# Normalizations of a four-layer gated cross-attention kernel: when GpSimd splits the weights, how normalized tiles are signalled, and how often statistics are taken

## The edit

Four things are done. First, in each normalization that has weights to split beside it, GpSimd waits for VectorE's normalized tiles (`rows_done`) before it begins to split. Second, VectorE writes five tiles and ScalarE three, each tile has its own signal, and TensorE begins to transpose when the first is there; where the unrounded transpose is kept too (`XF`, without gamma), its copy is made after `XTh` and `XTl`. Third, the double normalization of layer 2 takes statistics once: the mean of the normalized rows is zero and their variance is v/(v+eps), from which a second Newton sequence gives the second factor. Fourth, the output normalization of layer 2 becomes two scalar_tensor_tensor passes by tile instead of a tensor_scalar by tile and two tensor_tensor passes over all tiles; its DMA loads and memsets no longer wait for it.

```diff
@@ norm_stats
+            newton(dve, chain, v, y, w)
+            if twice:
+                u, r2 = var2[0:rows, 0:tiles], rstd2[0:rows, 0:tiles]
+                chain.step(dve.tensor_tensor(w, y, y, ALU.mult))
+                chain.step(dve.tensor_tensor(w, w, mv[0:rows, 0:tiles, 1], ALU.mult))
+                chain.step(dve.tensor_scalar(u, w, EPS, None, ALU.add))
+                newton(dve, chain, u, r2, w)
+                chain.step(dve.tensor_tensor(y, y, r2, ALU.mult))
...
+        def newton(dve, chain, v, y, w):
+
             chain.step(dve.tensor_scalar(y.bitcast(I32), v.bitcast(I32), -0.5, RSQRT_SEED, ALU.mult, ALU.add))
             chain.settle()
             for _ in range(NEWTON):
...
@@ ln_stage, VectorE
-                norm_stats(dve, chain, lambda t: X[:, t, :], TT)
-                apply_norm(dve, chain, X)
-                if gamma is not None:
-                    chain.settle()
-                    dve.wait_ge(applied, 1)
-                    norm_stats(dve, chain, lambda t: XN[:, t, :], TT)
-                    apply_norm(dve, chain, XN)
+                norm_stats(dve, chain, lambda t: X[:, t, :], TT, twice=twice)
+                for t in range(DT):
+                    dve.tensor_scalar(XN[:, t, :], X[:, t, :], rstd[:, t:t + 1], nmr[:, t:t + 1],
+                                      ALU.mult, ALU.add).then_inc(rows, 1)
@@ ln_stage, TensorE
-                pe.wait_ge(chain_of, steps)
                 for q, (c, h) in enumerate(LQ):
-                    if q == DC:
-                        pe.wait_ge(applied, rounds)
                     for i in range(4):
+                        t = 4 * h + i
+                        if c == 0:
+                            if t < DT:
+                                pe.wait_ge(rows, t + 1)
+                            else:
+                                pe.wait_ge(applied, t - DT + 1)
@@ ln_stage, ScalarE
+                    act.activation(XTh[:, c, cols], src_, ACT.Copy).then_inc(hi, 1)
+                    if XF is not None and gamma is None and q:
+                        full_copy(act, q - 1)
...
+            def full_copy(act, q):
+                c, h = LQ[q]
+                act.wait_ge(lo, q + 1)
+                act.activation(XF[:, c, h * HALF:(h + 1) * HALF], BANKS[q], ACT.Copy).then_inc(full, 1)
@@ GpSimd, ahead of the splits beside ln0x, ln3x, ln1x, ln2x, ln1f, ln2f and ln3f
+                pool.wait_ge(rows_done[before], DT)
                 for g in range(EARLY):
                     split_group(pool, g)
...
+                pool.wait_ge(rows_done[ln], DT)
                 split_qk(pool, 0)
                 split_v(pool, 0)
...
+            pool.wait_ge(rows_done["ln1f"], DT)
             pool.wait_ge(gw_in, 16)
...
+            pool.wait_ge(rows_done["ln2f"], DT)
             pool.wait_ge(kw_in, 48)
...
+            pool.wait_ge(rows_done["ln3f"], DT)
             pool.wait_ge(ew_in, 16 * DC)
@@ output normalization of layer 2
-            norm_stats(dve, chain, lambda t: Y2[:, t, :], TT)
+            norm_stats(dve, chain, lambda t: Y2[:, t, :], TT, shift=False)
             for t in range(TT):
-                ins = dve.tensor_scalar(Y2[:, t, :], Y2[:, t, :], rstd[:, t:t + 1], nmr[:, t:t + 1], ALU.mult, ALU.add)
+                ins = dve.scalar_tensor_tensor(Y2[:, t, :], Y2[:, t, :], mv[:, t, 0:1], rowb[:, GO, :],
+                                               ALU.subtract, ALU.mult)
             chain.step(ins)
             chain.settle()
-            all_rows = [P, TT, D]
-            chain.step(dve.tensor_tensor(Y2[:], Y2[:], rowb[:, GO, :].unsqueeze(1).broadcast_to(all_rows), ALU.mult))
-            chain.step(dve.tensor_tensor(X[:], X[:], Y2[:], ALU.add))
-            dve.drain().then_inc(out2_done, 1)
+            for t in range(TT):
+                ins = dve.scalar_tensor_tensor(X[:, t, :], Y2[:, t, :], rstd[:, t:t + 1], X[:, t, :],
+                                               ALU.mult, ALU.add)
```

More of the change, by code:

```diff
@@ L122, in flamingo_kernel @@
         nmr = sb("nmr", [P, TT])
+        var2 = sb("var2", [P, TT])
+        rstd2 = sb("rstd2", [P, TT])
         gl = sb("gl", [P, DC, 4])
@@ L286, in dve_consts, with norm_stats @@
                                   ALU.mult).then_inc(omm_set, 1)
-        def norm_stats(dve, chain, src, tiles, rows=P):
+        def norm_stats(dve, chain, src, tiles, rows=P, twice=False, shift=True):
             for t in range(tiles):
@@ L301, in norm_stats @@
             chain.settle()
+            newton(dve, chain, v, y, w)
+            if twice:
+                u, r2 = var2[0:rows, 0:tiles], rstd2[0:rows, 0:tiles]
+                chain.step(dve.tensor_tensor(w, y, y, ALU.mult))
+                chain.settle()
+                chain.step(dve.tensor_tensor(w, w, mv[0:rows, 0:tiles, 1], ALU.mult))
+                chain.settle()
+                chain.step(dve.tensor_scalar(u, w, EPS, None, ALU.add))
+                chain.settle()
+                newton(dve, chain, u, r2, w)
+                chain.step(dve.tensor_tensor(y, y, r2, ALU.mult))
+                chain.settle()
+            if shift:
+                chain.step(dve.scalar_tensor_tensor(nmr[0:rows, 0:tiles], mv[0:rows, 0:tiles, 0], -1.0, y,
+                                                    ALU.mult, ALU.mult))
+                chain.settle()
+        def newton(dve, chain, v, y, w):
             chain.step(dve.tensor_scalar(y.bitcast(I32), v.bitcast(I32), -0.5, RSQRT_SEED, ALU.mult, ALU.add))
@@ L310, in norm_stats @@
                 chain.settle()
-            chain.step(dve.scalar_tensor_tensor(nmr[0:rows, 0:tiles], mv[0:rows, 0:tiles, 0], -1.0, y,
-                                                ALU.mult, ALU.mult))
-            chain.settle()
         ln_done = {}
         QUADS = [(c, h) for c in range(DC) for h in range(NHALF)]
[L317 to L324, removed]
+        TWICE_STEPS = STAT_STEPS + 4 + 3 * NEWTON + 1
+        DT = 5
+        rows_done = {}
+        ln_full = {}
         def ln_stage(name, feature_major=True, XF=None, gamma=None):
-            steps = LN_STEPS * (2 if gamma is not None else 1)
+            twice = gamma is not None
+            steps = TWICE_STEPS if twice else STAT_STEPS
+            LQ = [(c, h) for h in range(NHALF) for c in range(DC)]
             chain_of = signal(name + "_steps")
+            rows = signal(name + "_rows")
             applied = signal(name + "_applied")
-            rounds = 2 if gamma is not None else 1
-            LQ = [(c, h) for h in range(NHALF) for c in range(DC)]
             ps = signal(name + "_transposed")
@@ L338, in ln_stage @@
             ln_done[name] = lo
+            rows_done[name] = rows
+            ln_full[name] = full
             @part(dve_parts, name)
@@ L352, in _, with apply_others @@
                         cols = slice(h * HALF, (h + 1) * HALF)
+                        src_ = BANKS[q] if gamma is None else XF[:, c, cols]
                         dve.wait_ge(hi, q + 1)
[L354 to L364, removed]
+                        dve.tensor_tensor(XTl[:, c, cols], src_, XTh[:, c, cols].bitcast(F32), ALU.subtract
+                                          ).then_inc(lo, 1)
+            def apply_others(act):
+                act.wait_ge(chain_of, steps)
+                for t in range(DT, TT):
+                    act.activation(XN[:, t, :], X[:, t, :], ACT.Identity, scale=rstd[:, t:t + 1],
+                                   bias=nmr[:, t:t + 1]).then_inc(applied, 1)
             if not feature_major:
-                part(act_parts, name)(lambda act, b: apply_other_half(act))
+                part(act_parts, name)(lambda act, b: apply_others(act))
                 return
@@ L371, in _ @@
             def _(pe, b):
-                pe.wait_ge(chain_of, steps)
                 for q, (c, h) in enumerate(LQ):
-                    if q == DC:
-                        pe.wait_ge(applied, rounds)
                     for i in range(4):
+                        t = 4 * h + i
[4 more added lines that the diff above has]
+                                pe.wait_ge(applied, t - DT + 1)
                         ins = pe.transpose(BANKS[q][:, i * P:(i + 1) * P],
-                                           XN[:, 4 * h + i, c * P:(c + 1) * P], ident[:])
+                                           XN[:, t, c * P:(c + 1) * P], ident[:])
                     ins.then_inc(ps, 1)
@@ L382, in _ @@
             def _(act, b):
-                apply_other_half(act)
+                apply_others(act)
                 for q, (c, h) in enumerate(LQ):
@@ L386, in _ @@
                     act.wait_ge(ps, q + 1)
[L387 to L395, removed]
-                        act.wait_ge(full, q + 1)
-                        src = XF[:, c, cols]
-                    act.activation(XTh[:, c, cols], src, ACT.Copy).then_inc(hi, 1)
+                    src_ = BANKS[q]
+                    if gamma is not None:
+                        src_ = XF[:, c, cols]
```

(32 more changed lines are left out.)

## The program it belongs to

```python
def _layernorm(x, axis=-1, eps=1e-05):
    m = jnp.mean(x, axis=axis, keepdims=True)
    v = jnp.var(x, axis=axis, keepdims=True)
    return (x - m) / jnp.sqrt(v + eps)

x = x + tanh(g_xattn[0]) * L0_xattn(_layernorm(x), ctx, ...)
x = x + tanh(g_ffn[0])   * L0_ffn(_layernorm(x), ...)
# the same for layers 1, 2 and 3; in layer 2 the attention normalizes its input again,
# and normalizes its output:
#   ln = layer_norm(latents, g_l, b_l)      # latents = _layernorm(x)
#   return layer_norm(out, g_o, b_o)        # out @ Wout
```

## The kernel as it stood

| | |
|---|---|
| time, median of 3 runs (lowest to highest) | 3106.89 us (3106.32 to 3107.22) |
| the profiled execution: time, span | 3108.29 us, 3106.5 us |
| mean granted TensorE clock, share of full speed | 0.883 |
| PE, DVE, ACT, POOL busy | 78%, 58%, 34%, 49% |
| chain that ended last: PE, DVE, ACT, issue, POOL | 69%, 20%, 5%, 3%, 1% |

### One profiled run, no edit

How to read it: one execution, slowest core, us unless ns; L and a number is a source line. 1 busy time by engine, 2 the same in 40 slices (tenths; PEclk the granted TensorE clock), 3 DMA queues, 4 the chain that set the end, 5 groups by cost and what they waited for, 6 DMA issues and landing times.

```text
span 3106.5 us, 38732 instructions
## 1 busy us (share of the span) xinstructions
PE 2421.0 (78%) x14610; PEld 1710.8 (55%) x14610; DVE 1815.1 (58%) x2932; ACT 1056.8 (34%) x1642; POOL 1536.8 (49%) x912
## 2 busy tenths in 40 slices
PE   1674899697899999457747659987968999994575
PEld 1662555486555555257547435546855555553564
DVE  5477555556555555556655674546565555547566
ACT  1122344122344444333512224431223444443334
POOL 2432678321487887315034136872226788781340
PEclk9687999799899999779857789997989999996788
DMA  3000000210000000001020010002100000000020
GB/s 98 22 1 26 13 2 3 82 30 18 21 3 13 9 5 3 11 11 40 12 84 2 1 31 8 4 1 82 41 15 13 9 11 6 3 3 11 11 51 29
DMA packets 101270, 64.88 MB, mean 21 GB/s; under 512 B 21113, under 2 KB 100320, under 8 KB 100832
## 3 DMA queue, kind: packets, MB, share of 16 engines
q1 hardware_dynamic: 101088, 62.47, 7.1%
HBM read 60.36 MB, written 2.10 MB: 20 GB/s over the span
## 4 chain that ended last, share of the span: by engine, by line
PE 69%; DVE 20%; ACT 5%; issue 3%; POOL 1%; DMA 1%; SPq 1%; PEldq 0%; ACTq 0%; DVEq 0%; POOLq 0%
PE PA L1375 13%; PE PA L1360 7%; PE PB L1360 7%; PE PTV L1325 4%; PE PA L228 4%; PE PTV L228 4%; PE PTV L229 4%; PE PTV L230 4%; PE PA L229 4%; PE PA L230 4%; PE PB L228 3%; DVE neg_max_parts L1743 2%; PE PB L230 2%; PE PB L229 2%; DVE stats L292 2%
## 5 line engine op out<-in xcount | busy, mean ns | idle before, releaser
L1201 POOL TENSOR_TENSOR p_sum<-p_sum,p 128x1024 f32<-128x1024 f32 x280 | 665.7, 2378 | 147.3 <-ACT p L1665 130.7
L1743 DVE TENSOR_REDUCE neg_max_parts<-PTV 128x2 f32<-128x1024 f32 x368 | 451.2, 1226 | 418.3 <-PE PTV L1325 418.2
L1375 PE MATMUL PA<-p,v 128*64 128x512 f32 (+1 forms) x1728 | 422.0, 603 | 6.3 <-ACT o_raw L1646 6.3
L1665 ACT ACTIVATE p<-PA 128x1024 f32<-128x1024 f32 x192 | 197.0, 1026 | 478.4 <-PE PA L1360 478.4
L377 PE MATMUL PA<-ident,XN 128*128 128x128 f32 x168 | 39.2, 422 | 245.6 <-DVE XN L322 245.6
L1375 PEld LDWEIGHTS PA<-p,v 128*64 128x64 f32 (+1 forms) x1728 | 107.2, 136 | 180.3 <-issue 131.8
L1325 PE MATMUL PTV<-k_hi,q_hi 64*128 64x512 f32 x736 | 172.1, 461 | 33.8 <-DVE neg_max_parts L1743 33.6
L1665 ACT ACTIVATE p<-PB 128x1024 f32<-128x1024 f32 x192 | 196.2, 1022 | 1.9 <-PE PB L1360 1.9
L377 PEld LDWEIGHTS PA<-ident,XN 128*128 128x128 f32 x168 | 33.9, 225 | 248.6 <-issue 209.8
L1761 DVE RECIPROCAL inv_sums<-PB 128x256 f32<-128x256 f32 x88 | 150.6, 1734 | 29.3 <-PE PB L1382 29.3
L1325 PEld LDWEIGHTS PTV<-k_hi,q_hi 64*128 64x128 f32 x736 | 71.2, 188 | 151.0 <-issue 95.1
(11 more groups left out here) (565 smaller groups left out, 7298.3 us busy)
## 6 DMA issues: line engine op xcount, KB each, us to landing
experts_raw<-in_L_ffn_w_dram SPq DMA_DIRECT2D x48, 256.0 KB, 4.2
experts_raw<-in_L_ffn_w_dram SPq DMA_DIRECT2D x12, 512.0 KB, 6.1
X<-in_x_dram SPq DMA_DIRECT2D x3, 1024.0 KB, 8.5
qk_raw<-in_L_xattn_Wq_dram SPq DMA_DIRECT2D x24, 128.0 KB, 2.2
prep_raw<-in_L_xattn_Wk_dram SPq DMA_DIRECT2D x16, 128.0 KB, 2.3
prep_raw<-in_L_xattn_Wv_dram SPq DMA_DIRECT2D x16, 128.0 KB, 2.3
prep_raw<-in_L_xattn_WqT_dram SPq DMA_DIRECT2D x16, 128.0 KB, 2.3
prep_raw<-in_L_xattn_Wo_dram SPq DMA_DIRECT2D x16, 128.0 KB, 2.3
```

The source lines that it names most:

```text
L1201: pool.tensor_tensor(PS[g % 2][:], first, PR[s % R][:], ALU.add).then_inc(add_p, 1)
L1375: ins = pe.matmul(OB[ROWS[hd], :], V[n // 2 % 2][0:kk, c, (n % 2) * P + hd * DH:(n % 2) * P + (hd + 1) * DH], PR[s % R][0:kk, hd, :], star ...
L1665: act.activation(PR[s % R][:], src, ACT.Exp).then_inc(ex, 1)
L1743: dve.tensor_reduce(NMX[g % 2][:, i % 2, :, i // 2], both, AX.X, ALU.max, negate=True).then_inc(m_red, 1)
```

## Timing with the edit

The kernel now needs 2.6% less time.

| | before | changed |
|---|---|---|
| time, median (lowest to highest) | 3107.05 us (3106.32 to 3108.22) | 3023.72 us (3018.99 to 3032.45) |
| profiled execution: time, span | 3108.29 us, 3106.5 us | 3032.45 us, 3030.7 us |
| mean granted TensorE clock | 0.883 | 0.898 |
| DVE busy | 1815.1 us | 1751.6 us |

The ratio is 0.9735 with an interval of 0.9712 to 0.9758: 83 us less. The changed kernel scatters more than the one before (0.4% from lowest to highest), and its profiled execution is its slowest, so sums of the trace come to 76 us. The granted clock is no rival cause: seven other runs of the kernel before lie between 3103.2 us (clock 0.893) and 3112.5 us (0.890), and the changed kernel's fastest and slowest runs had 0.901 and 0.898.

The account below looks back on a forecast made before the run. The prediction took VectorE's normalization work, for which TensorE waits, to lie on the path nearly in full. About 60, 10.5 and 10 us gave about 80 saved, less some 13 given back: 3040 us, range 3015 to 3070.

Parts of the forecast that it names:

- What the hold costs: Normalizations beside weight splits: Newton steps and row writing wait for GpSimd; moving the splits behind the rows frees about 60 us.
- What comes back: Six normalizations a sample: late halves delay first products and GpSimd meets VectorE's SBUF subtractions, 1 to 3 us each, some 13.
- The order of the copies: Where the unrounded transpose is kept, its copy moves behind XTh and XTl; the prediction named no size for this.
- The double normalization: Layer 2: first writing, a wait and a later stretch go, 14 small steps come; 5.3 us a sample, 10.5 in all.
- Signals by tile: Transposes start perhaps 0.7 us earlier in seven normalizations of each sample, 10 us.
- The output normalization: Layer 2's output normalization, fused into two passes by tile: counted as nothing.
- The strongest way to the other side: Prep stages: halves gate every first product and hold VectorE's subtractions, giving all 80 us and more back, 3120 us.

## Looking back

### Why the prediction was right, and where its size was off

**The main cause.** The kernel became 83 us faster (3107 to 3024) mainly because GpSimd no longer splits weights while VectorE takes the normalization's small steps and writes its rows. With nothing but the waits added to the kernel before, it took 3059.9 us, 47.7 less; with the waits taken out of the changed kernel it took 3078.3 us, 55 more. In the kernel before, a Newton step on 128 x 8 numbers, 0.17 us when alone, lasted 2.20 us when it fell beside GpSimd's 2.34 us subtraction, and ended with it. Timeline of the kernel before, GpSimd and then VectorE:

```profile
55.56 2.34 POOL L470 TENSOR_TENSOR prep_wl<-prep_raw,prep_wh 128x1024 fp32r<-128x1024 f32 x1
```

```profile
55.72 2.20 DVE L305 TENSOR_TENSOR ntmp<-rstd 128x8 f32<-128x8 f32 x1
```

It is no single case: of the 240 small steps of this size in that trace 49 took over 0.3 us, and each of the 49 ended 0.01 to 0.03 us after one of GpSimd's splits; with the waits added, none took over 0.3 us. The Trainium skill, page "SBUF — State Buffer", section "Who interferes with whom", says that GpSimd and VectorE share a pair of ports under an exclusive lock, that a VectorE instruction contends for it when it has two SBUF inputs while GpSimd's reads SBUF, or when it runs in a two-port mode such as a tensor_scalar may take, and that the later of the two blocks until the earlier has finished. The trace agrees: 2.20 us held out of 2.34.

**What the hold costs, forecast at about 60 us: right for the instructions it counted.** The long instructions were read as waiting inside the instruction, not as work. With the waits alone, the three Newton groups and the written rows fell from 112.5 to 52.1 us of VectorE's time, 60.4 us. The forecast left out the normalization's three other small steps, which were held too: they fell from 16.7 to 10.1 us, so that 67.0 us were freed.

**What comes back, forecast at 13 us: both ways were seen, the size was too small.** With the waits alone, 47.7 of the 67.0 us freed reached the end and some 19 did not. The prediction named two ways, products that wait for late halves and subtractions between SBUF tiles that meet GpSimd. The second shows in that kernel with 20.1 us of longer subtractions, not all of them on the path; four of them stood for 9.84 us beside the splits of the last feed-forward. The first shows as TensorE's waits of up to 1.91 us for a second weight group. From bn_stats to the last subtraction the normalizations ahead of products are 54.3 us shorter in sum, and the profiled execution 48.2 us, so some 13 us come back inside the normalizations and some 6 us behind them. The net, 47 us forecast and 47.7 measured, fits so well by luck: what is freed and what comes back were each put 6 to 7 us too low.

**The order of the copies, counted as nothing: the term that was missed.** The change also makes VectorE's subtraction read PSUM instead of an SBUF copy, by moving the copy behind it. The prediction did not price that at all. With the old order put back into the changed kernel it took 3043.4 us against 3023.4, 20 us. Most of it goes with the waits, which moved GpSimd's splits to just where these subtractions are: from two SBUF tiles they took 2.77 us on average in the last feed-forward, while from PSUM one takes 0.69 us in the middle of a 2.36 us GpSimd instruction. A part, at most 5 us by an estimate from the traces, is that ScalarE's copy no longer stands ahead of the subtraction; no run separates the two. The Trainium skill, page "SBUF — State Buffer", section "Who interferes with whom", says that a VectorE instruction with at most one SBUF input and outside the two-port modes does not contend with GpSimd; the 0.69 us agrees.

**The double normalization, forecast at 10.5 us: right.** With two statistics again the stretch from bn_stats to the rows grew by 4.8 us a sample, 9.5 in all; the medians say 14, and whether the rest is more than the scatter of the long attention behind it is open.

**Signals by tile, forecast at 10 us: too much, not settled.** With one signal for each engine's four tiles the kernel took 3031.1 us, 7 us more by the medians, with overlapping intervals. The first subtraction does come 2.57 us after the first row is begun, against 3.28 before, in a normalization where no split holds VectorE in either kernel (that of the second feed-forward). But beside the first normalization, where weights are split, the transposes come 1.0 us earlier and the second weight group's products 0.3 us later, because GpSimd, released one tile later, delivers its halves later.

**The output normalization, counted as nothing: nearly.** From its bn_stats to the next normalization's it takes 12.2 us (1267.41 to 1279.64) where it took 13.3 (1281.46 to 1294.77), 2.2 us in both samples. No run has this part alone.

**The sum.** 47.7 for the waits, 20.0 for the order of copies, 9.5 for the double normalization and 2.2 for the output normalization are 79.4 of 83.3 us. The parts lean on each other, so this is an account and not a proof; the 4 us that it leaves are what the signals by tile could have brought. The forecast of 3040 us was 16 us too slow: the 20 us of the copies were missing, and the signals were counted too high.

**The strongest way to the other side, 3120 us by halves that gate every first product and hold the subtractions, did not come.** The halves do gate, by 1.91 us at the longest wait beside the first normalization, and the new order keeps the subtractions it was applied to, 0.69 us each, out of GpSimd's way.

### What to carry to other kernels

When a tiny VectorE instruction is many times longer than its twins, look at what GpSimd does in the same microseconds: moving GpSimd's work behind the normalized rows took 48 us off this kernel without removing any work. Then look at what VectorE does in the new place, since the hold moves with GpSimd: letting subtractions read PSUM, with ScalarE's copy moved behind them, was worth 20 us more. A finer signal ahead of a join did not bring the products forward in the one place looked at, where the join's other input came later.

### What the runs showed of the hardware that was not expected

The hold went by where a subtraction reads: the same 128 x 512 subtraction took 0.69 us from PSUM and SBUF beside a GpSimd subtraction, and a mean of 2.5 to 2.8 us from two SBUF tiles in the last feed-forward. It works both ways: with the waits alone, GpSimd's first split of the decoder weights (128 x 2048, from 1455.49) took 2.34 us, and the first held subtraction was still running until 1456.07 beside it. The kernel before has 1.90 us for that split, with a small VectorE step waiting beside it:

```profile
1469.72 1.90 POOL L1024 TENSOR_SCALAR dec_hi<-dec_raw 128x2048 fp32r<-128x2048 f32 x1
```

That fits two engines taking turns, rather than one always yielding.
